# A fused spectral and depthwise convolution kernel on Trainium2: new layouts in the last stage, stores on another queue, and another order of small matmuls in the coefficient stage

### Which function is being tuned?

```python
# layer 0: a Hartley transform keeps 20 x 20 modes, mixes channels, is inverted and smoothed; a column mask follows
out_ht = out_ht.at[:, :, :M1, :M2].set(compl_mul2d(x_ht[:, :, :M1, :M2], w1))
y = dht_2d(out_ht) / (H * W)
y = gaussian_smoothing_4d(y)
return y * mask
...
# layer 1: 64 -> 256 channels, a filter on each 8 x 8 patch, a 7 x 7 depthwise convolution, gelu, 256 -> 64 channels
x = lax.conv_general_dilated(x, w_in, (1, 1), 'SAME', dimension_numbers=DN)
x = x + b_in[None, :, None, None]
xf = jnp.fft.rfft2(xp)
xf = xf * fft_filter
xp = jnp.fft.irfft2(xf, s=(P, P))
x = lax.conv_general_dilated(x, w_dw, (1, 1), 'SAME', dimension_numbers=DN, feature_group_count=C)
x = x + b_dw[None, :, None, None]
x = jax.nn.gelu(x, approximate=False)
x = lax.conv_general_dilated(x, w_out, (1, 1), 'SAME', dimension_numbers=DN)
return x + b_out[None, :, None, None]
```

### What does the change do?

In `coefs`, all small banks of a step stand ahead of its first block, instead of a share ahead of each. The coefficients are kept in DRAM and in SBUF as [unit, channel, 2 slots, 8] instead of [unit, 2 slots, channel, 8], so that one channel of `xs` is read in runs of 16 elements instead of 8; `xsh` is laid out to match. `zs` holds two channels side by side, so gelu writes with a step of two elements and the turn reads pairs. The output rows of all pairs but the last are stored from GpSimd's queue, one for each two units and each with a semaphore of its own, instead of from the queue of the loads, one per unit. The last eight rows alternate between the banks of `out_ps` and those of `z_ps`.

```diff
@@ coefs
-    def share(total, of, n):
-        return range(total * n // of, total * (n + 1) // of)
+    def share(total, n):
+        return range(total if n == 0 else 0)
...
-        st = [sb(f"coef_st{n}", [128, 2, C // CU, GS, CU, NJ]) for n in range(2)]
+        st = [sb(f"coef_st{n}", [128, 2, C, GS, NJ]) for n in range(2)]
...
-                            nc.vector.tensor_tensor(st[pair][:, b, :, s, :, 2 * jp:2 * jp + 2],
-                                                    c_ps[r % CR][b][:].rearrange("p j (u c) -> p u c j", c=CU),
-                                                    bias.unsqueeze(3).broadcast_to([128, C // CU, CU, 2]), ALU.add).then_inc(c_kept_dve, 1)
+                            nc.vector.tensor_tensor(st[pair][:, b, :, s, 2 * jp:2 * jp + 2],
+                                                    c_ps[r % CR][b][:].rearrange("p j c -> p c j"),
+                                                    bias.broadcast_to([128, C, 2]), ALU.add).then_inc(c_kept_dve, 1)
@@ conv
-        xs = [sb(f"xs{k}", [128, 2, NS, CU, NJ]) for k in range(XR)]
+        xs = [sb(f"xs{k}", [128, 2, NG, CU, GS * NJ]) for k in range(XR)]
-        xsh = [sb(f"xsh{k}", [128, 2, NS, CB, JR]) for k in range(SR)]
-        zs = [sb(f"zs{m}", [128, 32, NCOL]) for m in range(2)]
+        xsh = [sb(f"xsh{k}", [128, 2, NG, CB, GS, JR]) for k in range(SR)]
+        zs = [sb(f"zs{m}", [128, 16, NCOL, 2]) for m in range(2)]
...
+        def row_banks(j, banks):
+            return z_all if banks == 2 and j % 2 else o_ps
...
-                        if q == 0 and not first and u >= STORE_AT:
-                            store(i, u - STORE_AT)
...
-            def out_row(i, q, j):
+            def out_row(i, q, j, banks=1):
                 pe.wait_ge(turned, i * (2 * PIECES * QS) + 2 * PIECES * q + j + 2)
-                pe.wait_ge(o_kept, i * (NJ * QS) + NJ * q + j)
+                pe.wait_ge(o_kept, i * (NJ * QS) + NJ * q + j + 1 - banks)
+                into = row_banks(j, banks)
...
-                                nc.tensor.matmul(tile[0:PF, :, ts, :], op[k][:, side, at, :], xsh[unit % SR][:, :, :, c],
+                                nc.tensor.matmul(tile[0:PF, :, ts, :], op[k][:, side, at, :], xsh[unit % SR][:, :, :, c].rearrange("p b g s j -> p b g (s j)"),
...
-                out_row(PAIRS, 0, j)
+                out_row(PAIRS, 0, j, 2)
...
-            nat = xs[k][:, :, :, half * CB:(half + 1) * CB].rearrange("p b s c j -> p (b s) c j")
-            moved = xsh[unit % SR][:].rearrange("p b s c j -> p (b s) c j")
+            nat = xs[k][:, :, :, half * CB:(half + 1) * CB].rearrange("p b g c (s j) -> p (b g) (c s) j", j=NJ)
+            moved = xsh[unit % SR][:].rearrange("p b g c s j -> p (b g) (c s) j")
...
-                                            nc.scalar.activation(zs[u // (UNITS // 2)][:, (u * CB + c) % 32, :], z_ps[bank % 4][:, c % 2 * NCOL:(c % 2 + 1) * NCOL],
+                                            nc.scalar.activation(zs[u // (UNITS // 2)][:, (u * CB + c) % 32 // 2, :, c % 2], z_ps[bank % 4][:, c % 2 * NCOL:(c % 2 + 1) * NCOL],
...
-                                    zs[m][:].rearrange("p c (t j) -> p t j c", j=JR)[:, :, p, :]).then_inc(turned, 1)
+                                    zs[m][:].rearrange("p c (t j) e -> p t j c e", j=JR)[:, :, p]).then_inc(turned, 1)
...
+            def store(i, j):
+                pool.wait_ge(left_kept, i * (NJ * QS) + j + 1)
+                pool.wait_ge(o_kept, i * (NJ * QS) + j + 1)
+                pool.wait_ge(middle_set, j + 1)
+                pool.dma_start(out[2 * i - 2:2 * i, :, 2 * P * j:2 * P * (j + 1)].rearrange("b o h w -> (b o) h w"),
+                             image[:, j]).then_inc(image_out[j], 16)
...
+                for j in range(NJ):
+                    at = unit - STORE_AT - 2 * j
+                    if at > 0 and at % (QS * UNITS) == 0:
+                        store(at // (QS * UNITS), j)
```

More of the change, by code:

```diff
@@ L673, in banks_before @@
                 [second_bank(0, m) for m in range(4 * len(live(0)))]
-        of, names = len(blocks(k)), []
+        names = []
         if k + 1 < STEPS:
-            names += [second_bank(k + 1, m) for m in share(4 * len(live(k + 1)), of, n)]
+            names += [second_bank(k + 1, m) for m in share(4 * len(live(k + 1)), n)]
         if k + 2 < STEPS:
-            names += [first_bank(k + 2, m) for m in share(4 * len(live(k + 2)), of, n)]
+            names += [first_bank(k + 2, m) for m in share(4 * len(live(k + 2)), n)]
         return names
@@ L704, in coefs @@
         stored = [sem(f"coef_stored{n}") for n in range(2)]
-        bias = bias_f[:].rearrange("p (u c) -> p u c", c=CU)
+        bias = bias_f[:].unsqueeze(2)
         block = ctx.enter_context(nc.Block())
@@ L721, in _ @@
                     sp.dma_start(coef_d[first:first + 2, g].rearrange("b p n -> p b n"),
-                                 st[pair][:].rearrange("p b u s c j -> p b (u s c j)")).then_inc(stored[pair], 16)
+                                 st[pair][:].rearrange("p b c s j -> p b (c s j)")).then_inc(stored[pair], 16)
             for pair in range(2):
@@ L796, in _ @@
                         act.wait_ge(c_done, r + 1)
-                        nc.scalar.copy(st[pair][:, 1, :, s, :, 2 * jp:2 * jp + 2],
-                                       c_ps[r % CR][1][:].rearrange("p j (u c) -> p u c j", c=CU)).then_inc(c_kept_act, 1)
+                        nc.scalar.copy(st[pair][:, 1, :, s, 2 * jp:2 * jp + 2],
+                                       c_ps[r % CR][1][:].rearrange("p j c -> p c j")).then_inc(c_kept_act, 1)
         @block.vector
@@ L838, in _ @@
                         for b in range(2):
-                            nc.gpsimd.tensor_copy(st[pair][:, b, :, GS - 1],
-                                                  bias.unsqueeze(3).broadcast_to([128, C // CU, CU, NJ])).then_inc(const_set, 1)
+                            nc.gpsimd.tensor_copy(st[pair][:, b, :, GS - 1], bias.broadcast_to([128, C, NJ])).then_inc(const_set, 1)
                     pool.wait_ge(c_kept_act, 3 * (before[k] + n + 1))
-                    part = st[pair][:, 1, :, s, :, 0:6]
-                    nc.gpsimd.tensor_tensor(part, part, bias.unsqueeze(3).broadcast_to([128, C // CU, CU, 6]), ALU.add).then_inc(biased, 1)
+                    part = st[pair][:, 1, :, s, 0:6]
+                    nc.gpsimd.tensor_tensor(part, part, bias.broadcast_to([128, C, 6]), ALU.add).then_inc(biased, 1)
 def first_row(n):
@@ L896, in conv @@
         bin_col = sb("bin_col", [128, CH])
-        z_ps = [ctx.enter_context(nc.psum_tensor(f"z_ps{i}", [128, 512], F32)) for i in range(4)]
+        z_all = ctx.enter_context(nc.psum_tensor("z_ps", [128, 4, 512], F32))
+        z_ps = [z_all[:, i] for i in range(4)]
         o_ps = ctx.enter_context(nc.psum_tensor("out_ps", [128, 4, 512], F32))
@@ L903, in conv @@
         o_done, o_kept = sem("out_done"), sem("out_kept")
-        left_kept, middle_set, image_out = sem("left_kept"), sem("middle_set"), sem("image_out")
+        left_kept, middle_set, last_out = sem("left_kept"), sem("middle_set"), sem("last_out")
+        image_out = [sem(f"image_out{j}") for j in range(NJ)]
         flat_in, mid_step, mid_act, mid_done, mid_kept = map(
@@ L908, in conv @@
         block = ctx.enter_context(nc.Block())
+        def row_banks(j, banks):
+            return z_all if banks == 2 and j % 2 else o_ps
         @block.sync
         def _(sp):
-            sp.sem_inc(image_out, 16 * NJ)
             def load(n):
@@ L917, in load @@
                     sp.wait_ge(z_done, CU // 2 * (n - XR + 1))
-                sp.dma_start(xs[k][:].rearrange("p b (g s) c j -> p b g (s c j)", s=GS),
+                sp.dma_start(xs[k][:].rearrange("p b g c n -> p b g (c n)"),
                              coef_d[2 * i:2 * i + 2, :, :, unit * GS * CU * NJ:(unit + 1) * GS * CU * NJ].rearrange("b g p n -> p b g n"))\
@@ L922, in load, with run @@
                              op_d[:, :, unit * CU:(unit + 1) * CU].rearrange("p s c o -> p s (c o)")).then_inc(xs_in[k], 16)
[L924 to L931, removed]
+            def run(i):
                 for q in range(QS):
@@ L942, in _ @@
             for i in range(PAIRS):
-                run(i, i == 0)
+                run(i)
             for j in range(NJ):
-                store(PAIRS, j)
-            sp.wait_ge(image_out, 16 * NJ * (PAIRS + 1))
+                sp.wait_ge(left_kept, PAIRS * (NJ * QS) + j + 1)
+                sp.wait_ge(o_kept, PAIRS * (NJ * QS) + j + 1)
+                sp.wait_ge(middle_set, j + 1)
+                sp.dma_start(out[B - 2:B, :, 2 * P * j:2 * P * (j + 1)].rearrange("b o h w -> (b o) h w"), image[:, j]).then_inc(last_out, 16)
+            sp.wait_ge(last_out, 16 * NJ)
         @block.tensor
@@ L959, in out_row @@
                         for b in range(2):
```

(23 more changed lines are left out.)

### What did one profiled run look like?

How to read it: one execution, slowest core, us unless ns; L and a number is a source line. 1 busy time by engine, 2 the same in 40 slices (tenths; PEclk the granted TensorE clock), 3 DMA queues, 4 the chain that set the end, 5 groups by cost and what they waited for, 6 DMA issues and landing times.

```text
span 2910.1 us, 80912 instructions
## 1 busy us (share of the span) xinstructions
PE 2714.6 (93%) x34900; PEld 2184.1 (75%) x34900; DVE 1700.6 (58%) x1810; ACT 1567.1 (54%) x3308; POOL 645.0 (22%) x657
## 2 busy tenths in 40 slices
PE   8989697699999996999999999999999999999996
PEld 6489597677777775887787787787787787777773
DVE  7222125535646444576676676676676676767665
ACT  0412122255555553776576576576676666666662
POOL 0000001024444444223122122122122222222220
PEclk9999897699999998999999999999999999999996
DMA  2399982037777688655866866766766766757763
GB/s 52 130 336 252 221 239 76 14 161 304 300 322 300 294 340 349 213 184 178 280 190 189 274 194 198 253 197 199 254 194 212 242 196 217 242 182 234 230 187 137
DMA packets 560613, 637.72 MB, mean 219 GB/s; under 512 B 14071, under 2 KB 473570, under 8 KB 541282
## 3 DMA queue, kind: packets, MB, share of 16 engines
q1 hardware_dynamic: 559662, 629.19, 64.5%
q0 software_dynamic: 608, 3.48, 0.5%
HBM read 380.70 MB, written 251.92 MB: 217 GB/s over the span
## 4 chain that ended last, share of the span: by engine, by line
PE 55%; DMA 3%; SPq 1%; DVE 1%; issue 0%; POOL 0%; ACT 0%; DVEq 0%; ACTq 0%; POOLq 0%
PE z_ps L981 30%; PE z_ps L983 13%; PE out_ps L960 12%; DMA op<-op_scratch 3%; SPq L921 0%; DVE zt L1069 0%; DVE image L1087 0%; POOL xsh L1016 0%; SPq L918 0%; SPq L928 0%; ACT zs L1037 0%; PE out_ps L996 0%; DVEq L880 0%; ACT mid L1046 0%; ACTq L880 0%
## 5 line engine op out<-in xcount | busy, mean ns | idle before, releaser
L981 PE MATMUL z_ps<-xsh,op 128*64 128x180 f32 x8192 | 1341.8, 320 | 61.4 <-POOL xsh L1016 60.8
L981 PEld LDWEIGHTS z_ps<-xsh,op 128*64 128x64 f32 x8192 | 1092.1, 136 | 263.3 <-issue 200.5
L983 PE MATMUL z_ps<-xs,op 128*64 128x160 f32 x8192 | 1262.2, 313 | 0.0
L1037 ACT ACTIVATE zs<-z_ps,bdw_all 128x198 f32<-128x198 f32 x2048 | 757.9, 423 | 514.8 <-PE z_ps L983 507.6
L983 PEld LDWEIGHTS z_ps<-xs,op 128*64 128x64 f32 x8192 | 899.4, 136 | 0.5
L1069 DVE STREAM_TRANSPOSE zt<-zs 128x704 f32<-128x704 f32 x576 | 803.7, 1448 | 64.3 <-ACT zs L1037 38.4
L1016 POOL COPY xsh<-xs 64x640 f32<-64x640 f32 x512 | 364.3, 715 | 1318.0 <-PE z_ps L983 967.6
L1087 DVE TENSOR_TENSOR image<-out_ps,image 128x704 f32<-128x704 f32 (+1 forms) x384 | 298.7, 820 | 336.7 <-PE out_ps L960 336.7
L1014 ACT COPY xsh<-xs 64x640 f32<-64x640 f32 x512 | 371.4, 726 | 82.4 <-DMA op<-op_scratch 70.2
L960 PE MATMUL out_ps<-zt,wout_at 32*64 32x352 f32 x8192 | 378.1, 477 | 22.4 <-DVE image L1087 18.8
L828 DVE TENSOR_TENSOR coef_st<-c_ps,bias_f 128x512 f32<-128x512 f32 x360 | 239.8, 689 | 265.0 <-PE c_ps L766 253.4
(11 more groups left out here) (89 smaller groups left out, 1311.6 us busy)
## 6 DMA issues: line engine op xcount, KB each, us to landing
coef_scratch<-coef_st SPq DMA_DIRECT2D x40, 4096.0 KB, 13.0
xs<-coef_scratch SPq DMA_DIRECT2D x256, 640.0 KB, 4.8
op<-op_scratch SPq DMA_DIRECT2D x256, 512.0 KB, 5.8
padded<-in_x SPq DMA_DIRECT2D x128, 512.0 KB, 5.6
out<-image SPq DMA_DIRECT2D x64, 1024.0 KB, 9.3
op_scratch<-region SPq DMA_DIRECT2D x16, 512.0 KB, 8.0
region<-in_w SPq DMA_DIRECT2D x1, 6400.0 KB, 38.4
region<-in_taps POOLq DMA_DIRECT2D x4, 784.0 KB, 7.7
```

The lines of the kernel that those rows point to most:

```text
L981: nc.tensor.matmul(tile[0:PF, :, ts, :], op[k][:, side, at, :], xsh[unit % SR][:, :, :, c], start=side == 0, stop=side == 1, skip_group_ch ...
L983: mm = nc.tensor.matmul(tile[PF:128, :, ts, 0:NJ], op[k][:, side, at, :], xs[k][:, :, :, at], start=side == 0, stop=side == 1, skip_group_ ...
L1037: nc.scalar.activation(zs[u // (UNITS // 2)][:, (u * CB + c) % 32, :], z_ps[bank % 4][:, c % 2 * NCOL:(c % 2 + 1) * NCOL], ACT.Gelu, bias= ...
```

### How long did it take before?

| | before |
|---|---|
| median of 3 runs | 2916.17 us |
| the profiled execution | 2911.96 us |
| its span | 2910.1 us |
| mean granted TensorE clock | 0.961 |
| TensorE busy | 2714.6 us (93%) |
| VectorE busy | 1700.6 us (58%) |
| ScalarE busy | 1567.1 us (54%) |
| GpSimd busy | 645.0 us (22%) |
| 16 DMA engines, hardware queue | 64.5% |

### What did the forecast say?

The prediction took TensorE to bound both stages, leaving only its waits and the end to win. It summed 32 + 14 + 3 + 12 - 4 = 57 us less, giving 2859 us, range 2832 to 2886.

### Did it help?

New time over old: 0.968, so faster.

The changed kernel took 2823.99 us (median of 4 runs, 2818.68 to 2824.82) against 2916.53 us for the kernel before (4 runs, 2914.69 to 2917.17): ratio 0.968, 95% interval 0.9663 to 0.9697. That is 92.5 us less.

What follows compares the result with a forecast made beforehand.

Steps and rivals of the forecast that it cites:

- only its waits and the end can be won: Premise for both stages: TensorE is busy all 20 us at full clock from 1720 to 1740 us.
- Stores: Conv stage: output rows spread over twice the time and off the load queue fit almost; 32 us back.
- The last rows: End of the kernel: two bank sets let VectorE's work overlap the wait for TensorE; some 14 us less.
- two sets of banks: Last rows: six rows at about 2.8 us replace eight at 4.45 us; some 14 us less.
- the turns: Nine turns ahead of the last rows, 11.86 us: reading pairs halves a turn's cost, a guess; 3 us counted.
- The runs of 16 give nothing: the matmuls stream at the same pace: Coefficient layout read by TensorE's matmuls: longer runs leave their pace the same; no gain.
- The coefficient stage: Blocks back to back go at TensorE's pace, narrowly; some 12 us gained, with 4 us lost to bunching last stores.
- fewer changes between kinds of matmul: Coefficient stage: TensorE switches matmul kind less often; together with hidden smoothing some 12 us.
- smoothing hidden behind the small banks: Coefficient stage: smoothing hidden behind the head; together with fewer changes of matmul kind some 12 us.
- the last stores: Coefficient stage: its last stores bunch and cost 4 us.
- The rival, a slower gelu pacing TensorE: Units without a row: gelu's stepped writes a third longer make ScalarE pacer, over 100 us, near 2970; chance slower 0.08.

### Why was the prediction right in its way and wrong in its size?

The direction was right, the size was not: 57 us less was forecast, 92.5 us less was measured, below the range. In the two profiled executions, 87.8 us apart, the gain has four parts: 29.6 us in the quarters in which output rows are stored, 23.7 us in the pace of the conv stage's matmuls, 17.6 us in the coefficient stage and 16.9 us at the end. The forecast had the first and the last right, put the second at nothing and the third at 8 us. It began from "only its waits and the end can be won", because TensorE is busy all the time at full clock; that is the premise which failed, for TensorE's busy time fell by 60 us with as many instructions.

- **Stores: right.** The forecast had 32 us from spreading the output rows over twice the time and moving them off the queue of the loads. With the stores alone put back the kernel took 2855.36 us and kept 57.9 of the 92.5 us; in the two traces the part is 29.6 us. Before the change the DMA engines were full (share 1.04 and 1.06 from 1600 to 1640 us) while eight rows of 1 MB left within eight units, and TensorE stood 36.9 us in all for coefficients that came late; after it, 16.0 us. With the spacing alone put back the kernel took 2845.44 us, so the spacing carries about 25 us and the other queue about 10, in this order of steps. This is the largest single part.

- **The last rows: right.** The forecast had 14 us for two sets of banks and 3 us for the turns. From the last z matmul to the end the kernel needs 33.0 us instead of 49.9, 16.9 less. Put back alone, the second set is worth 12.3 us of that stretch and the turns 5.1 us. That 14 us was near is luck in part. The forecast's own figures, six rows at 2.8 us for eight at 4.45, give 18.8 us and not 14. In the traces the eight rows end 14.8 us after the turns instead of 32.7, 17.9 us less, and the stores, which had hidden behind slow rows, then bunched and gave 5.6 us back. A row also came out shorter than the 2.8 us counted on, since the granted clock, at 0.50 (1.2 GHz) from 2801 to 2805 us after TensorE had stood still for 4.5 us, was back at 0.98 (2.4 GHz) from 2805 to 2811 us, once the rows followed each other without a pause (2.65 us a row, then 1.44 us); with one set of banks TensorE stood still 1.8 us before each row, and the clock stayed at 0.50.

- **"The runs of 16 give nothing: the matmuls stream at the same pace": wrong, and the largest miss.** The forecast put the coefficient layout at nothing, with no row for it. A quarter (16 units) without stores went from 51.89 to 51.15 us, 23.7 us over 32 quarters, and with the old coefficient layout alone put back it was 51.88 us again and the kernel took 2842.23 us, 20 us lost. With the single-element turns alone put back it stayed 51.14 us. A busy row at full clock does not say that a matmul is at its limit. The forecast looked at the coefficients, whose runs grew from 8 to 16 elements, and not at their shifted copy, whose runs grew from 9 to 18, and there the gain lies: the matmuls that read the copy started 158.6, 153.7, 152.7 and 156.7 ns apart in the four channels of a unit, and start 152.4 to 152.6 ns apart in all four now, which is 0.75 us a quarter, all of it. Of the coefficients all channels were read in the same runs of 8, and channel 2 lost next to nothing (152.7 against 152.4 ns), so runs of 16 by themselves seem indeed to give nothing; no run changed one operand alone.

  The Trainium skill's page "SBUF — State Buffer" says under "Specifications (TRN2)" that reads want two hits in each 16-byte line. The runs of 8 floats (32 bytes) meet that rule. A run of 9 floats (36 bytes) starts 0, 4, 8 or 12 bytes past a multiple of 16 for channels 0 to 3, counted from the start of the copy's buffer (if that lies on such a multiple, which no view shows); so by the rule it leaves one float alone in a line for channels 0 and 3 and for no other, and the new runs of 18 floats, which start at 0 or 8, leave none. The trace agrees: channels 0 and 3 lost 6.2 and 4.2 ns a matmul, channels 1 and 2 only 1.1 and 0.3.

- **The coefficient stage: mis-sized.** The forecast had 12 us for fewer changes between kinds of matmul and for smoothing hidden behind the small banks, less 4 us for the last stores, 8 in all; the conv stage's first matmul came 17.6 us earlier, and with the banks spread again the kernel took 2837.87 us, 17 us lost. From its first to its last matmul the stage went from 554.7 to 536.1 us. The term that failed is what "fewer changes between kinds of matmul" is worth. A full step went from 30.0 to 28.7 us with no wait in either, nine changes less at about 0.15 us each, and over the stage the matmuls alone gained some 19 us. The other two terms nearly cancel: five waits for VectorE, late from smoothing, are gone (5.4 us), but the waits at the end of the stage, where VectorE itself waits for the bunched stores of coefficients, grew from 3.6 to 9.9 us, 6.3 us more where 4 were forecast. The page "TensorEngine Tiling (Array Packing)" of the Trainium skill says under "Key Properties" that changing the tiling mode drains TensorE. The trace agrees as far as it goes: among the three kinds (64x128, 100x32 and 128x128 weights) about 0.15 us went at each change; that a drain is the reason, no run shows.

- **The rival, a slower gelu pacing TensorE: did not come.** Writing with a step of two elements took 440 ns instead of 423, 4%, not a third. The paired reads took a turn from 1448 to 882 ns, which freed 323 us of VectorE and, but for the nine turns at the end, moved nothing that can be measured: with the pairs alone undone, the kernel took 2822.43 us. By the rule that the Trainium skill's page "SBUF — State Buffer" states under "Specifications (TRN2)", two hits in each 16-byte line, single elements 792 bytes apart are dear and pairs cheaper, with which the trace agrees.

What stays open: the losses of the parts put back one by one add to 79 us, not 92.5. The quarters in which rows are stored exceed the others by 11 to 21 us in the profiled executions of the five kernels with spread stores, and the changed kernel has the largest figure; that spread of 10 us is nearly the size of the gap, but no run shows that it is the cause. The 1.1 ns that a matmul of channel 1 lost is not explained. Coefficients and shifted copy were not put back one at a time, and spaced stores on the queue of the loads were not tried.

### What carries over to other kernels?

An engine that the profile shows busy all the time can still run faster: where one matmul form fills the stage, read the start-to-start time of its instructions, one operand slice at a time, and compare it over layouts, since a per cent there outweighs most waits. Where slices of the same shape differ, look at where their runs start and how long they are. Group small matmuls by kind: here every change of kind cost TensorE time that no wait row showed. And spread large stores over the stage before looking at their queue; a faster VectorE in a stage that TensorE paces was worth here only what stands alone at the end.

### What did the runs show of the hardware that was not expected?

- Matmuls that read a float32 moving operand in runs of 9 elements started 158.6, 153.7, 152.7 and 156.7 ns apart, by where in the buffer the runs begin (0, 4, 8 and 12 bytes past a multiple of 16), and in runs of 18 elements 152.4 to 152.6 ns apart, at full clock; a quarter became 1.4% shorter.
- A change between kinds of matmul cost about 0.15 us, without a wait in the profile.
- Eight stores of 1 MB beside steady loads cost 5.9 to 7.2 us a burst at one per unit, and 1.6 to 3 us at one for each two units.
- VectorE's 32x32 turn of 704 elements took 1448 ns from single elements 792 bytes apart and 882 ns from pairs; ScalarE's writes with a step of two elements cost 4%.
